# One convolution tap moved from VectorE into TensorE's projection, for four of eight units of a state-space layer

## The chip, the cores and the metric

The kernel runs on one core of a Trainium2 chip. The metric is the device time of one execution in microseconds (us), lower is better. All tensors are float32. A core has TensorE (matrix products, written PE in the rows below, and PEld for its weight loads), VectorE (DVE), ScalarE (ACT), GpSimd (POOL) and SyncE (SP, which issues DMAs here); each runs its own list of instructions in order and waits for the others on semaphores.

## The reference, cut to what matters

The model has four layers, each followed by a sum with its input and a layer norm: a selective state-space layer, a mixture of eight experts, a long convolution by a companion-matrix kernel, and a gated layer with fp4 rounding. Only the first one is touched. Its input x has 4 batches of 1024 positions and 256 channels:

```python
xc = jnp.transpose(x, (0, 2, 1))
xc = jax.lax.conv_general_dilated(xc, conv_w, window_strides=(1,), padding=[(pad, pad)],
                                  feature_group_count=d_model)      # 4 taps per channel, pad = 1
xc = xc + conv_b[None, :, None]
...
proj = xc @ Win + b_in
delta = proj[..., :n]
B_in = proj[..., n:n + inner].reshape(bsz, seq_len, n, -1).mean(axis=-1)
C = proj[..., n + inner:].reshape(bsz, seq_len, n, -1).mean(axis=-1)
A = -jnp.exp(A_log)[None, None, :]
dA = jax.nn.softplus(delta) * A
A_bar = jnp.exp(dA)
...
_, h = jax.lax.associative_scan(combine, (A_bar, B_bar), axis=1)
y = C * h @ Wout + b_out
```

The convolution is one number per channel and tap. A channel's tap times a channel's row of Win is the same product whichever is multiplied first, so xc @ Win can be summed tap by tap.

## The kernel before

The first layer works on eight units of half a batch each: unit u is half h = u // 4 (512 positions) of batch b = u % 4. Channels lie on the 128 partitions, in KT = 2 groups k, so every step on a unit has two pieces of 128x512.

A unit passes these steps, each a function of the code:

- `x_turned(u)` (PE): eight 128x128 transposes of x into two banks of PSUM, in two halves p.
- `x_cols_in(u)` (ACT, L660): copies each half into `xT`, which keeps all units with a margin of zeros.
- `first_taps(u)` (ACT, L672): `xc` = tap 0 times `xT`, plus the bias; one instruction per k.
- `convolve(u)` (DVE, L1371): taps 1, 2 and 3; each tap is two instructions `xc = xT(shifted) * cw + xc`, so six per unit, with a wait after each pair.
- `project(u)` (PE, L996): two matmuls of `w96` (Win with the pairs of B and C already averaged, 96 columns) with `xc`, into the unit's bank.
- `rows_in(u)` (ACT, L681): three copies out of the bank into the rows of delta, B and C.

Then, for each half h of all four batches: `soft_arg(h)` (DVE, L1423), `soft_log(h)` (ACT, L689 and L691, with a table load between), `soft_plus(h)` (DVE, L1429 on), `a_bar(h)` (ACT), `scan(h)` (DVE, up to L1446, which sets `scanC_ready`), and on PE `out_rows(j)` for eight position tiles j (L1026 and L1027), `logits_scan(h)` (L1031) and the layer norm `ln1_in(j)` (DVE).

The order on each engine is written out by hand, and each engine keeps it whatever arrives first. On PE the order from unit 5 on is: x_turned(5), project(1), x_turned(6), logits_in(0), project(2), project(3), x_turned(7), parts_turned, project(4), logits_in(1), project(5), parts_product, then a filler `stay_busy(24)` (24 products of the identity, L930, whose result nobody reads), then out_rows(0), logits_scan(0), project(6), out_rows(1), project(7). parts_turned needs the last columns of unit 7 in `xT`; out_rows(0) needs `scanC_ready`. On ACT it is: x_cols_in and first_taps of units 0 to 5, rows_in(0), rows_in(1), x_cols_in(6), first_taps(6), rows_in(2), rows_in(3), x_cols_in(7), first_taps(7), soft_log(0), rows_in(4), a_bar(0), four copies into `woG` (L722), rows_in(5). On DVE:

```python
convolve(2)
...
convolve(3)
convolve(4)
soft_arg(0)
convolve(5)
soft_plus(0)
convolve(6)
scan(0)
convolve(7)
```

`soft_arg(0)` waits for the first of rows_in(3); `soft_plus(0)` waits for soft_log(0). GpSimd fills constants until 4.5 us and then has nothing until `roots(0)` of the first layer norm, at 58.4 us.

Of the kernel before, what the change touches and what calls it, by code (L numbers as in the profile page):

```python
# [8 lines left out]
ALU = mybir.AluOpType  # L9
# [4 lines left out]
B, L, D = 4, 1024, 256  # L14
TB = L // P
NT = B * TB
KT = D // P
# [3 lines left out]
TAPS = 4  # L21
WIDE = 6 * NS
HL = L // 2
EDGE = TAPS - 2

E = 8
H = 1024
# [39 lines left out]
def build(nc, x, conv_w, conv_b, Win, b_in, Wout, b_out, A_log, gate_w, gate_b, w1, b1, w2, b2,  # L67
          ka, kb, kc, w_gate, w_up, w_down, out):
    ctx = ExitStack()
    with ctx:  # L70
# [28 lines left out]
        W2 = sb("W2", [P, E * HT * D])  # L99
# [35 lines left out]
        at = [0]  # L135
# [12 lines left out]
        at = [0]  # L148
# [4 lines left out]
        s_u, s_v, s_q, s_y = [carve(W1, at, L) for _ in range(4)]  # L153
        assert at[0] <= W1_CUR
        at = [B * KT * (L + 4) + (B - 1) * KT * L]
        assert at[0] <= E * HT * D

        at = [0]
# [120 lines left out]
        def unit_bank(u):  # L279
            return bank(UNIT_BANK[u])  # L280
# [9 lines left out]
        def s(name):  # L290
            if name not in S:
                S[name] = sem(name)
            return S[name]
# [166 lines left out]
        def _(pool):  # L460
# [24 lines left out]
            nc.gpsimd.memset(woG, 0.0).then_inc(s("pool_consts"), 1)  # L485
            nc.gpsimd.memset(vw[:, :, 0:1], 0.0).then_inc(s("pool_consts"), 1)
            nc.gpsimd.memset(zero_rows, 0.0).then_inc(s("rows_zero"), 1)
            def roots(g, var, done, own):

                pool.wait_ge(s(var), g + 1)  # L490
                r, m = own(rstd), own(minus)
                nc.gpsimd.tensor_tensor(r, own(ve), neghalf[:, :], ALU.pow).then_inc(s(var + "_pow"), 1)  # L492
                pool.wait_ge(s(var + "_pow"), 2 * g + 1)
                nc.gpsimd.tensor_tensor(m, r, own(mv[:, :, 0]), ALU.mult).then_inc(s(var + "_pow"), 1)
                pool.wait_ge(s(var + "_pow"), 2 * g + 2)
                nc.gpsimd.tensor_scalar(m, m, -1.0, None, ALU.mult).then_inc(s(done), 1)
# [426 lines left out]
        def _(pe):  # L923
# [8 lines left out]
            def x_turned(u):  # L932
                h, b = u // B, u % B
                pe.wait_ge(s(f"x_in{2 * b + h}"), 16)
                for p in range(2):
                    if u:
                        pe.wait_ge(s("xT_ready"), 2 * u + p - 1)
                    for k in range(KT):
                        for j in range(2):
                            last = nc.tensor.transpose(bank(p)[:, 256 * k + P * j:256 * k + P * j + P],  # L940
                                                       X[:, b * TB + 4 * h + 2 * p + j, k * P:(k + 1) * P], ident[:, :])
                    last.then_inc(s("x_transposed"), 1)
# [18 lines left out]
            def logits_in(h):  # L961
                pe.wait_ge(s("xT_ready"), 2 * B * (h + 1))
                pe.wait_ge(s("gwT_ready"), 2)
                for k in range(KT):
                    for b in range(B):
                        last = nc.tensor.matmul(bank(6 + h)[32 * b:32 * b + 2 * NS, :], gwT[:, k, :],
                                                xT[:, b, k, 1 + HL * h:1 + HL * (h + 1)],
                                                start=(k == 0), stop=False, skip_group_check=True)
                last.then_inc(s("logits_x"), 1)
# [10 lines left out]
            def parts_product():  # L980
# [4 lines left out]
                                         start=(k == 0), stop=(k == KT - 1), skip_group_check=True)  # L985
                last.then_inc(s("woG_done"), 1)

            def project(u):
                h, b = u // B, u % B
                pe.wait_ge(s("convolved"), u + 1)  # L990
                if u == 0:
                    pe.wait_ge(s("w96_ready"), 1)
                if u >= 4:
                    pe.wait_ge(s("rows_in"), 3 * (BANK_BY[u] + 1))
                for k in range(KT):
                    last = nc.tensor.matmul(unit_bank(u)[0:WIDE, :], w96[:, k, :], xc[b][:, k, HL * h:HL * (h + 1)],  # L996
                                            start=(k == 0), stop=(k == KT - 1))
                last.then_inc(s("proj_done"), 1)

            x_turned(0)  # L1000
# [4 lines left out]
            gate_turned()  # L1005
            x_turned(5)
            project(1)
            x_turned(6)
            logits_in(0)
            project(2)  # L1010
            project(3)
# [331 lines left out]
        def _(dve):  # L1343
# [19 lines left out]
            def convolve(u):  # L1363
                h, b = u // B, u % B
                n = HL - h
                own = slice(HL * h, HL * h + n)
                dve.wait_ge(s("first_tap"), KT * (u + 1))
                dve.wait_ge(s("gwT_ready"), 1)
                for tap in range(1, TAPS):
                    for k in range(KT):  # L1370
                        last = V.scalar_tensor_tensor(out=xc[b][:, k, own], in0=xT[:, b, k, HL * h + tap:HL * h + tap + n],  # L1371
                                                      scalar=cw[:, k, tap:tap + 1], in1=xc[b][:, k, own],
                                                      op0=ALU.mult, op1=ALU.add)
                        if tap < TAPS - 1:
                            last.then_inc(s("tap_added"), 1)
                            if k == KT - 1:
                                dve.wait_ge(s("tap_added"), KT * ((TAPS - 2) * u + tap))
                last.then_inc(s("convolved"), 1)

            convolve(0)  # L1380
# [479 lines left out]
```

## Time and profile before

| | |
|---|---|
| three timed runs | 1026.55, 1028.25, 1028.83 us; median 1028.25 us |
| the profiled execution | 1026.3 us, of which the span of the trace is 1024.1 us |
| busy in the span | PE 94%, DVE 61%, POOL 46%, ACT 42% |
| mean granted clock of TensorE | 0.979 of full speed |
| first layer, to the start of project(7)'s rows_in | 0 to 62 us |
| routing of the experts, expert loop, long convolution, last layer | the rest |

Busy time is a share of the whole span; the stage of the change is its first 62 us, in which VectorE has hardly a pause and TensorE several.
### The profile page before, as it was taken

What the parts mean: (1) busy time and instruction counts of PE and PEld (TensorE: products, weight loads), DVE (VectorE), ACT (ScalarE), POOL (GpSimd) and SP (SyncE); (2) the same over time, 40 slices, a digit from 0 to 9 for tenths busy, and PEclk for the clock granted to TensorE, in tenths of its full rate; (3) what the DMA queues carried; (4) which work ended last, traced back from release to release, by engine and by line L of the source; (5) the groups of instructions that cost most, each with busy time, mean ns of one, the idle gap of its engine ahead of it and who ended that gap; (6) DMA issues with size and microseconds to landing.
All of it is one profiled execution on the core that took longest, in us unless ns stands there. A gap on an engine that the chain in (4) does not pass through costs nothing.

```text
span 1024.1 us, 22145 instructions
## 1 busy us (share of the span) xinstructions
PE 963.6 (94%) x6230; PEld 810.2 (79%) x6231; DVE 627.9 (61%) x1819; ACT 427.5 (42%) x1144; POOL 469.8 (46%) x623
## 2 busy tenths in 40 slices
PE   6788889999999999999999999579999999999996
PEld 4436889999999999999999999469776666666664
DVE  6988715555554545454025445341698899999985
ACT  7754634343444444443434343363223333333332
POOL 1032034343434334444343443330268888888873
PEclk9998999999999999999999999879999999999998
DMA  5059855686879889996977755550000000000000
GB/s 176 13 177 359 250 167 161 200 204 198 232 231 258 237 244 270 289 255 191 266 234 208 229 161 153 148 115 2 1 1 17 15 15 15 15 15 15 15 15 26
DMA packets 126029, 148.38 MB, mean 145 GB/s; under 512 B 52560, under 2 KB 104604, under 8 KB 125344
## 3 DMA queue, kind: packets, MB, share of 16 engines
q1 hardware_dynamic: 111288, 128.67, 40.2%
q0 software_dynamic: 13680, 19.05, 9.8%
q8 instruction: 19, 0.31, 0.1%
q10 hardware_dynamic: 1016, 0.14, 0.1%
q14 instruction: 26, 0.21, 0.1%
HBM read 120.19 MB, written 31.84 MB: 148 GB/s over the span
## 4 chain that ended last, share of the span: by engine, by line
PE 82%; DVE 9%; ACT 3%; issue 2%; DMA 1%; POOL 1%; ACTq 0%; POOLq 0%; DVEq 0%; SPq 0%
PE bank L1104 25%; PE bank L1114 24%; PE bank L1272 14%; PE bank L1310 8%; PE bank L1284 2%; DVE W L1371 2%; PE bank L1134 1%; PE bank L1214 1%; PE bank L1203 1%; PE bank L1222 1%; PE bank L930 1%; DMA x_rows<-X,scatter_ids 1%; PE bank L1193 1%; PE bank L1259 1%; PE bank L996 1%
## 5 line engine op out<-in xcount | busy, mean ns | idle before, releaser
L1104 PEld LDWEIGHTS bank<-X,W 128*128 128x128 f32 x2272 | 266.2, 193 | 5.6 <-issue 1.4
L1104 PE MATMUL bank<-X,W 128*128 128x128 f32 x2272 | 267.0, 276 | 1.3 <-ACT X L801 1.2
L1114 PE MATMUL bank<-W,X 128*128 x1136 | 257.0, 379 | 0.7 <-DVE X L1606 0.7
L1114 PEld LDWEIGHTS bank<-W,X 128*128 128x128 f32 x1136 | 210.3, 190 | 26.8 <-issue 1.1
L532 POOL DMA_INDIRECT x_rows<-X,scatter_ids x71 | 114.5, 1613 | 250.8 <-ACT X L806 108.6
L793 ACT ACTIVATE X<-bank,b1T 128x128 f32<-128x128 f32 x568 | 162.2, 369 | 92.0 <-PE bank L1104 90.8
L1606 DVE TENSOR_TENSOR X<-bank,X 128x256 f32<-128x256 f32 x71 | 30.1, 425 | 261.1 <-PE bank L1114 261.1
L1272 PE MATMUL bank<-W 128*128 128x352 f32 x512 | 157.0, 460 | 0.9 <-ACT W L854 0.9
L1595 DVE SCALAR_TENSOR_TENSOR W<-kac,W 128x64 f32<-128x64 f32 x511 | 145.8, 285 | 16.5
L1272 PEld LDWEIGHTS bank<-W 128*128 128x128 f32 x512 | 94.8, 190 | 48.8 <-ACT W L854 1.4
L806 ACT ACTIVATE X<-X 128x256 f32<-128x256 f32 x71 | 36.1, 509 | 204.9 <-DVE X L1606 204.9
L521 POOL DMA_INDIRECT X<-x_rows,gather_ids x72 | 72.9, 1012 | 61.9 <-POOL gather_ids L518 57.3
L594 POOL TENSOR_TENSOR W<-W 128x256 f32<-128x256 f32 (+1 forms) x64 | 79.6, 1244 | 43.3 <-DVE W L1731 43.3
L1310 PE MATMUL bank<-W 128*128 128x256 f32 (+1 forms) x384 | 94.6, 388 | 0.5 <-ACT W L866 0.5
L1310 PEld LDWEIGHTS bank<-W 128*128 128x128 f32 (+1 forms) x384 | 67.8, 189 | 18.3 <-issue 10.6
L890 ACT ACTIVATE X<-X,W (+1 forms) x32 | 19.2, 601 | 125.4 <-POOL W L582 125.4
L580 POOL TENSOR_TENSOR W<-W,neghalf 128x1 f32<-128x1 f32 x64 | 42.4, 663 | 57.1 <-DVE W L1709 57.1
L518 POOL COPY gather_ids<-table_id 128x1 int32 (+1 forms) x72 | 52.2, 725 | 32.8 <-DVE table_id L1580 32.7
L595 POOL TENSOR_TENSOR W<-W 128x256 f32<-128x256 f32 (+1 forms) x64 | 64.2, 1003 | 5.0
L930 PE MATMUL bank<-ident 128*128 128x128 f32 x372 | 47.7, 292 | 17.2 <-ACT X L739 16.5
L930 PEld LDWEIGHTS bank<-ident 128*128 128x128 f32 x372 | 46.7, 208 | 19.6 <-issue 17.2
L492 POOL TENSOR_TENSOR rstd<-ve,neghalf 128x4 f32<-128x4 f32 x16 | 17.4, 1089 | 80.7 <-DVE ve L1487 69.6
(251 smaller groups left out, 1142.1 us busy)
## 6 DMA issues: line engine op xcount, KB each, us to landing
W<-in_L_ffn_w SPq DMA_DIRECT2D x79, 1024.0 KB, 11.9
x_rows<-X SPq DMA_DIRECT2D x16, 512.0 KB, 8.5
X<-in_L_attn_x SPq DMA_DIRECT2D x8, 512.0 KB, 8.8
t_rows<-k_rows SPq DMA_DIRECT2D x4, 1024.0 KB, 9.0
R<-t_rows SPq DMA_DIRECT2D x4, 1024.0 KB
X<-x_rows SPq DMA_DIRECT2D x8, 512.0 KB, 7.5
out<-X SPq DMA_DIRECT2D x32, 128.0 KB, 1.7
v_rows<-W SPq DMA_DIRECT2D x3, 1024.0 KB, 10.5
```

The lines of the kernel that those rows point to most:

```text
L518: nc.gpsimd.tensor_copy(gather_ids[k][:, :], table_id[:, bass.ds(t, 1)]).then_inc(s("gather_copied"), 1)
L521: pool.indirect_dma_start(out=xg[k], out_offset=None, in_=x1_rows, in_offset=bass.IndirectOffsetOnAxis(ap=gather_ids[k][:, :].bitcast(U32) ...
L532: pool.indirect_dma_start(out=x2_rows, in_=y_out[k], in_offset=None, compute_op=ALU.add, out_offset=bass.IndirectOffsetOnAxis(ap=scatter_i ...
L594: link(nc.gpsimd.tensor_tensor(w_, w_, m_, ALU.subtract))
L595: return nc.gpsimd.tensor_tensor(blocks(dst), blocks(w_), scale.unsqueeze(2).broadcast_to([P, nb, FB]), ALU.mult)
L793: last = nc.scalar.activation(hT[k][:, q, :], bank(2 + 2 * k + hb)[:, P * (q % 4):P * (q % 4 + 1)], ACT.Relu, bias=b1T[:, bass.ds(e * HT + ...
L930: nc.tensor.matmul(to[:, 0:P], ident[:, :], ident[:, :], start=True, stop=True)
L1104: last = nc.tensor.matmul(bank(2 + 2 * k + hb)[:, P * q:P * q + P], w1_cur[k][:, kt, (4 * hb + q) * P:(4 * hb + q + 1) * P], xgT[k][:, kt, ...
L1114: last = nc.tensor.matmul(bank(6)[:, 0:D], hT[k][:, q, :], W2[:, bass.ds(e * (HT * D) + q * D, D)], start=(q == 0), stop=(q == HT - 1))
L1272: last = nc.tensor.matmul(psum[m][:, half, 0:FHALF], qxT[k][:, kt, :], wguT[m][:, kt, FHALF * half:FHALF * half + FHALF], start=(kt == 0), ...
L1310: last = nc.tensor.matmul(bank(4 + k)[:, 0:D], hqT[0:w, r, :], wdnT[0:w, r, :], start=(r == 0), stop=(r == FT - 1))
L1595: V.scalar_tensor_tensor(out=vw[:, then, 1:], in0=a_1, scalar=vw[:, now, KD:KD + 1], in1=vw[:, now, 0:KD], op0=ALU.mult, op1=ALU.add).then ...
```

## The change

For units 2, 3, 4 and 5 (`TAPPED`), tap 1 is no longer added by DVE. GpSimd makes a second set of weights once, `w96_tap` = `w96` times tap 1 of each channel, and `tap_product(u)` on PE multiplies it with the shifted columns of `xT` and adds that in the unit's bank, beside project(u). For units 2 and 3 it runs ahead of project(u) and starts the bank; for units 4 and 5 it follows the two matmuls of project(u) and carries the signal `proj_done`.

```diff
+TAPPED = (2, 3, 4, 5)
...
+            pool.wait_ge(s("consts_in"), 16 * 3)
+            pool.wait_ge(s("w96_ready"), 1)
+            for k in range(KT):
+                nc.gpsimd.tensor_scalar(w96_tap[:, k, :], w96[:, k, :], cw[:, k, 1:2], None, ALU.mult).then_inc(s("w96_ready"), 1)
...
+            def tap_product(u, first):
+                h, b = u // B, u % B
+                pe.wait_ge(s("xT_ready"), 2 * u + 2)
+                pe.wait_ge(s("w96_ready"), 1 + KT)
+                for k in range(KT):
+                    last = nc.tensor.matmul(unit_bank(u)[0:WIDE, 0:HL - h], w96_tap[:, k, :], xT[:, b, k, 1 + HL * h:1 + HL * (h + 1) - h],
+                                            start=(first and k == 0), stop=False, skip_group_check=True)
+                return last
...
+                begun = u in TAPPED and h == 0
                 for k in range(KT):
                     last = nc.tensor.matmul(unit_bank(u)[0:WIDE, :], w96[:, k, :], xc[b][:, k, HL * h:HL * (h + 1)],
-                                            start=(k == 0), stop=(k == KT - 1))
+                                            start=(k == 0 and not begun), stop=(k == KT - 1), skip_group_check=True)
+                if u in TAPPED and not begun:
+                    last = tap_product(u, False)
                 last.then_inc(s("proj_done"), 1)
...
             project(1)
+            tap_product(2, True)
             x_turned(6)
+            tap_product(3, True)
             logits_in(0)
...
-                for tap in range(1, TAPS):
+                for tap in range(2 if u in TAPPED else 1, TAPS):
```

On PE, from x_turned(5) to project(3), the order before (L940 is x_turned, L996 project, L966 logits_in; names are bank of PSUM, weights or data):

```order
L940 MATMUL bank0<-ident,X 128x128 x8
L996 MATMUL bank1<-W2,R 96x512 x2
L940 MATMUL bank0<-ident,X 128x128 x8
L966 MATMUL bank3<-W2,R 32x512 x8
L996 MATMUL bank2<-W2,R 96x512 x2
```

and of the change, where L947 is x_turned, L1013 project, L1000 tap_product and L973 logits_in:

```order
L947 MATMUL bank0<-ident,X 128x128 x8
L1013 MATMUL bank1<-W2,R 96x512 x2
L1000 MATMUL bank2<-W2 96x512 x2
L947 MATMUL bank0<-ident,X 128x128 x8
L1000 MATMUL bank2<-W2 96x512 x2
L973 MATMUL bank3<-W2,R 32x512 x8
L1013 MATMUL bank2<-W2,R 96x512 x2
```

Two pairs of matmuls now stand ahead of logits_in(0) and project(2). Further on, from parts_turned's last transposes to out_rows(0), PE had before (L984 parts_product, L930 the filler):

```order
L977 MATMUL bank0<-ident,V_first 128x32 x2
L996 MATMUL bank1<-W2,R 96x512 x2
L966 MATMUL bank3<-W2,R 32x512 x8
L996 MATMUL bank1<-W2,R 96x512 x2
L984 MATMUL bank0<-R 32x32 x8
L930 MATMUL bank0<-ident 128x128 x24
L1026 MATMUL bank0<-V_first,R 128x512
```

and has with the change (L991 parts_product, L937 the filler):

```order
L984 MATMUL bank0<-ident,V_first 128x32 x2
L1013 MATMUL bank1<-W2,R 96x512 x2
L1000 MATMUL bank1<-W2 96x511 x2
L973 MATMUL bank3<-W2,R 32x512 x8
L1013 MATMUL bank1<-W2,R 96x512 x2
L1000 MATMUL bank1<-W2 96x511 x2
L991 MATMUL bank0<-R 32x32 x8
L937 MATMUL bank0<-ident 128x128 x24
L1047 MATMUL bank0<-V_first,R 128x512
```

Two more pairs stand ahead of parts_product, of the filler and of out_rows(0). On DVE, from convolve(3) to soft_plus(0), the change has the same steps with four instructions in place of six in each convolve (L1392):

```order
L1392 SCALAR_TENSOR_TENSOR W1<-W2,R,W1 128x512 x4
L1392 SCALAR_TENSOR_TENSOR W2<-W2,R 128x511 x4
L1444 SCALAR_TENSOR_TENSOR W1<-R 128x512
L1392 SCALAR_TENSOR_TENSOR W2<-W2,R 128x511 x4
L1450 SCALAR_TENSOR_TENSOR W1<-R,W1 128x512
```

The two steps that wait for ScalarE, soft_arg(0) (L1444) and soft_plus(0) (L1450), stand where they stood.

## Rows read from the trace of the kernel before

**Rows 1.** which share of the span each engine is busy, from the page

```profile
PE 963.6 (94%) x6230; PEld 810.2 (79%) x6231; DVE 627.9 (61%) x1819; ACT 427.5 (42%) x1144; POOL 469.8 (46%) x623
```

**Rows 2.** chain of waits, 8 to 66 us; start us, us, what: shares, then pieces

```profile
by line: DVE W L1371 34.6%; PE bank L996 10.3%; PE bank L1027 5.3%; ACT W L672 5.3%; issue 4.8%; ACT R L681 4.7%; ACT L691 4.4%; PE bank L1026 3.8%; PE bank L1031 2.7%; DVE R L1443 2.2%; ACT W L691 2.2%; ACT W L689 2.0%; ACT W L660 1.9%; DV
...
30.95 2.51 PE bank L996 x4
...
40.05 0.64 ACT W L691
...
50.89 0.70 DVE R L1446
...
52.86 2.00 PE bank L1027 x2
54.86 1.55 PE bank L1031 x2
...
59.19 1.05 PE bank L1027 x2
...
62.00 0.69 ACT R L681
```

**Rows 3.** timeline of VectorE; start us, us, line, operation, idle before and releaser; L1389 ends w96

```profile
13.95 0.23 DVE L1389 TENSOR_SCALAR R<-R 128x128 f32<-128x128 f32 x1
...
26.58 8.54 DVE L1371 SCALAR_TENSOR_TENSOR W<-W,R 128x512 f32<-128x512 f32 x12
...
35.63 4.30 DVE L1371 SCALAR_TENSOR_TENSOR W<-W,R 128x511 f32<-128x511 f32 x6
40.71 0.69 DVE L1429 SCALAR_TENSOR_TENSOR W<-R,W 128x512 f32<-128x512 f32 x1 [0.78 <-ACT W L691]
```

**Rows 4.** timeline of TensorE, same columns; L996 project, L940 x_turned, L966 logits_in, L930 filler

```profile
21.07 1.88 PE L996 MATMUL bank<-W,R 128*96 128x512 f32 x4
22.78 1.04 PE L940 MATMUL bank<-ident,X 128*128 128x128 f32 x8
23.75 1.93 PE L966 MATMUL bank<-W,R 128*32 128x512 f32 x16
...
37.16 1.96 PE L996 MATMUL bank<-W,R 128*96 128x512 f32 x4
39.05 1.93 PE L966 MATMUL bank<-W,R 128*32 128x512 f32 x16
...
42.80 0.35 PE L984 MATMUL bank<-R 128*32 128x32 f32 x16
43.08 5.62 PE L930 MATMUL bank<-ident 128*128 128x128 f32 x48
51.72 1.14 PE L1026 MATMUL bank<-V_first,R 64*128 64x512 f32 x4 [3.02 <-DVE R L1446]
```

**Rows 5.** timeline of ScalarE, same columns; L681 rows_in, L660 x_cols_in

```profile
30.23 2.09 ACT L681 ACTIVATE R<-bank,R 32x512 f32<-32x512 f32 x3
33.48 2.08 ACT L681 ACTIVATE R<-bank,R 32x512 f32<-32x512 f32 x3 [1.17 <-PE bank L996]
35.59 1.07 ACT L660 COPY W<-bank 128x508 f32<-128x508 f32 x2
...
45.69 2.09 ACT L681 ACTIVATE R<-bank,R 32x512 f32<-32x512 f32 x3
```

**Rows 6.** timeline of GpSimd, same columns; the nearest operation to the new products

```profile
59.85 0.24 POOL L496 TENSOR_SCALAR minus<-minus 128x4 f32<-128x4 f32 x1
...
73.17 1.19 POOL L496 TENSOR_SCALAR minus<-minus 128x4 f32<-128x4 f32 x1
```

**Rows 7.** stretches: busy us and count per engine, granted clock, DMA share, GB/s

```profile
8.00:11.00 3.00, 3.00 (x15) 2.63 (x15) 1.83 (x4) 2.71 (x5) 0.00 (x0) 1.00 1.10 360
32.00:35.00 3.00, 3.00 (x11) 1.79 (x9) 2.93 (x5) 1.78 (x4) 0.00 (x0) 0.54 0.00 0
53.00:56.00 3.00, 3.00 (x4) 1.25 (x5) 2.96 (x5) 0.00 (x0) 0.00 (x0) 0.50 0.00 0
```

More of the change, by code:

```diff
@@ L155, in build @@
         at = [B * KT * (L + 4) + (B - 1) * KT * L]
+        w96_tap = carve(W2, at, KT, WIDE)
         assert at[0] <= E * HT * D
@@ L1376, in convolve @@
                             if k == KT - 1:
-                                dve.wait_ge(s("tap_added"), KT * ((TAPS - 2) * u + tap))
+                                dve.wait_ge(s("tap_added"), KT * ((TAPS - 2) * u + tap - sum(m <= u for m in TAPPED)))
                 last.then_inc(s("convolved"), 1)
```

## The prediction

> **What bounds the kernel now.** First the shares: TensorE is busy for 94% of the span [rows 1], so whatever starts its long expert loop earlier or later moves the end with it. The change lies ahead of that loop, in the first 62 us, and there the chain of waits is read next. Its shares in that stretch say VectorE's convolve (L1371) 34.6%, project (L996) 10.3% [rows 2]. That looks like a VectorE bound, but the pieces in order say more. The chain goes by project(3) at 30.95 to ScalarE, there through soft_log(0) (L691, 40.05), back to VectorE up to the end of scan(0) (L1446, 50.89), and then to TensorE: L1027 of out_rows(0), L1031 of logits_scan(0), and on to rows_in(7) at 62.00 [rows 2]. So three engines hand over to each other, and it has to be asked at each hand-over who is late once VectorE is faster.
>
> VectorE's own timeline answers the first of these: already now it stands idle for 0.78 us ahead of soft_plus(0) (L1429, 40.71), and ScalarE's L691 ends that wait [rows 3]. ScalarE is as late as VectorE at this point; all VectorE time saved ahead of 40.71 counts only as far as ScalarE's chain gets shorter too.
>
> **What is removed.** Eight instructions of VectorE, two in each of units 2, 3, 4 and 5. Twelve took 8.54 us [rows 3], so 0.71 each, 5.7 us together. All of them stand ahead of soft_plus(0). convolve(5) began at 35.63 [rows 3]; with 5.7 us less VectorE would stand ready for soft_plus(0) long before ScalarE.
>
> **What ScalarE then waits for.** Its order is rows_in(2), rows_in(3), x_cols_in(7), first_taps(7), soft_log(0), all without a gap from 33.48 on. Before, rows_in(2) began at 30.23 when ScalarE came free, and rows_in(3) stood 1.17 us idle until 33.48 for project(3) [rows 5]; project(3) was itself late through VectorE [rows 2]. With the change, project(3) needs no late VectorE result: convolve(2) ends 1.4 us earlier and convolve(3) 2.8. But TensorE has more to do ahead of it. I lay its order out anew from project(1), whose start at 21.07 nothing of the change moves. A pair of matmuls of this shape took 22.78 - 21.07 = 1.71 us, x_turned(6) 23.75 - 22.78 = 0.97, logits_in 39.05 + 1.93 less the overlap with what follows, about 1.9 [rows 4]. Then:
> - tap_product(2) 22.78 to 24.49, x_turned(6) to 25.46, tap_product(3) to 27.17, logits_in(0) to 29.05;
> - project(2) to 30.77, project(3) to 32.48.
>
> rows_in(2) now waits for project(2), to 30.8 in place of 30.23, but rows_in(3) follows at once. A group of three takes 35.59 - 33.48 = 2.11 us [rows 5], so x_cols_in(7) begins at 30.8 + 4.2 = 35.0 in place of 35.59. That is all that is left of 5.7 us at this hand-over: 0.6 us. VectorE gives the rest back in two waits of about 3 us, ahead of soft_arg(0) and of soft_plus(0). From there on ScalarE and VectorE do what they did before, so soft_plus(0) falls at 40.1 and scan(0) ends at 50.89 + 0.70 - 0.58 = 51.0.
>
> **What TensorE does with the 0.6 us.** After x_cols_in(7) it has parts_turned, project(4), the new tap_product(4), logits_in(1), project(5), the new tap_product(5), parts_product and the filler. project(4) began at 37.16 [rows 4], now at 36.6. project(4) with its wait took 39.05 - 37.16 = 1.89; logits_in(1) and project(5) together 42.80 - 39.05 = 3.75; parts_product 43.08 - 42.80 = 0.28; the filler 5.62 [rows 4]. With two new pairs at 1.71: 36.6 + 1.89 + 1.71 + 3.75 + 1.71 + 0.28 + 5.62 = 51.55. The filler used to end 3.02 us before out_rows(0) at 51.72 [rows 4], so that much cover is gone: the two pairs use 3.4 of it. out_rows(0) now starts behind the filler, at about 51.5: 0.2 us earlier than before. rows_in(5), which out_rows(0) needs too, ended at 45.69 + 2.09 = 47.78 [rows 5], 5.0 us behind the start of parts_product at 42.80 [rows 4]; behind the new one at 45.7 the same distance gives 50.7, still ahead of 51.5.
>
> **What the closed gap is worth.** Behind the idle 3.02 us, TensorE's granted clock was 0.50 from 53 to 56 [rows 7], the 1.2 GHz level. There L1027 took 2.00 us, against 1.05 for the same two instructions at 59.19, and L1031 1.55 [rows 2], which at full clock should be about 1.05, the price of L1027's two instructions of the same 512 columns. That is 0.95 + 0.5 = 1.45 us on the path. With TensorE busy until out_rows(0) begins, I expect that stretch at full clock, and the sum is -0.2 - 1.45 = -1.65 us.
>
> Against it stands the pause that remains, from the end of x_turned(7) (32.5 + 1.0) to parts_turned at 36.1, about 2.6 us (parts_turned waits for x_cols_in(7), 35.0 + 1.07 [rows 5]). Before, an idle time like this fell ahead of project(3), and the clock fell inside it: 0.54 in the stretch from 32 to 35 [rows 7], and project(3) took 2.51 in place of 1.71 [rows 2]. If the clock falls behind the new pause, project(4) and tap_product(4) pay, and nothing hides that since the filler now ends last: between 0.8 (as project(3)) and 1.45 (as out_rows(0)). The sum is then -0.85 to -0.2. Both ends are as near, so the forecast is the middle of -1.65 and -0.2, about **-0.9 us**.
>
> **GpSimd's products.** Two TENSOR_SCALAR of 128x96 behind w96, which VectorE finishes at 13.95 + 0.23 = 14.2 us (L1389) [rows 3]. The same operation on a 128x4 tile took 0.24 us alone and 1.19 beside a busy VectorE [rows 6]. The new ones are larger, so an estimate from twice 0.24 to a few us; even at 4 us they are done at 18.2, ahead of 22.78 where they are first needed. Queued behind them is only roots(0), which GpSimd did not reach before 58 us. Cost nothing, in a cover of 4.6 us ahead of tap_product(2).
>
> **A rule of the Trainium skill.** The rows show that transposes alone kept the granted clock at 1.00: from 8 to 11 us, where TensorE did little else than x_turned, the clock stood at 1.00 [rows 7]. The Trainium skill, page "TensorE: Matmul & The Clock Gate", section "Part 4: PE-mode transpose", says that work in transpose mode does not count as busy for the clock. By that rule the x_turned(7) ahead of the pause would be no help, the clock would be low behind it for certain, and the sum would be the -0.2 end or rival 2 below; by the row it is the forecast's middle.
>
> **The rivals.**
> 1. *VectorE is the bound after all and the 5.7 us arrive.* For it speaks its 34.6% of the chain [rows 2]; against it the wait for L691 that is there already [rows 3]. -5.7 us.
> 2. *Slower: the filler becomes the bound.* From the end of x_cols_in(7) (about 36.1) to the end of scan(0) (51.0) TensorE has 14.9 us for work that takes 15.4 at full clock. It decides from there: each us more is paid whole. If project(4) and tap_product(4) run wholly at the low clock, as L1027 did (2.00 for 1.05), they take 3.3 us more, out_rows(0) starts at 54.9, and if the clock does not come back for it either, the whole is 3.1 us slower; with the clock back, +1.7.
> 3. *The clock gains more than once.* The dips of the clock shift with the work; if a second stretch like that at 53 to 56 is spared further on, that is another 1.45, so -3.0 us.
> 4. *Nothing reaches the end*: the change's saving and its costs cancel within 0.2 us, for instance since rows_in(2), which now waits for TensorE, eats the 0.6 us.
>
> **How the numbers follow.** The sum stands against the profiled execution, 1026.3 us (span 1024.1 and 2.2 around it). The timed runs have 1026.55, 1028.25 and 1028.83; the middle of all four is 1027.4, and I take the change from there: 1027.4 - 0.9 = 1026.5. Forecast (1025.7 to 1027.2): 0.62. Rival 1 (1021.7): 0.04. Rival 2 (1029.1 to 1030.5): 0.12. Rival 3 (1024.4): 0.16. Rival 4 (1027.4): 0.06. A measurement of this kernel can tell about 0.2% (2.1 us) from no change. Faster by over that: rivals 1 and 3 and 0.04 of the forecast's edge, 0.24. Slower: rival 2, 0.12. The rest 0.64. The range 1024.4 to 1029.1 leaves out rival 1, most of rival 2 and some of rival 3, under 2 in 10.
>
> **What would show it.** In the new profile: convolve of units 2 to 5 with four instructions of 0.71; VectorE idle near 3 us ahead of soft_arg(0) (released by rows_in) and ahead of soft_plus(0) (released by soft_log(0)); rows_in(2) released by project(2) near 30.8; x_cols_in(7) near 35.0 and the end of scan(0) near 51.0; out_rows(0) right behind the filler with no idle time, and the granted clock high through it. A scan that ends at 48 or less would prove the forecast wrong, and so would a filler that ends after 53; a stretch after out_rows(0) that differs by more than its start does would mean that something outside this reading was moved.

## The result and the profile after

The change took 1022.58 us (median of 22 executions), the kernel before beside it 1027.55 (22 executions): ratio 0.9964, 95% interval 0.9949 to 0.9978. That is 5.0 us by the medians and 3.7 by the ratio (2.3 to 5.2 by its interval), where 0.9 was forecast and 1024.4 was the low end of the range. A second comparison on another chip (e10 below) gave 1021.92 against 1027.88, ratio 0.995 [0.9934, 0.9966]. Single executions of either kernel lie up to 10 us above the rest; medians and ratios are not moved by them.

The profiled span went from 1024.1 to 1019.5 us, so 4.6 less. Another 0.4 us lies outside the span: the two profiled executions took 1026.3 and 1021.34 us, 2.2 and 1.8 more than their spans, and so it is, within 0.1 us, in every execution of the runs below without and with the moved taps. What in the change brings this is not known. Busy times hardly moved. GpSimd has two recorded instructions more than before (623):

```profile
PE 966.2 (95%) x6246; PEld 809.8 (79%) x6247; DVE 622.5 (61%) x1811; ACT 426.9 (42%) x1144; POOL 471.1 (46%) x625
```

**The first stage came as forecast.** VectorE's timeline (start us, us, engine, line, operation, idle before and releaser; L1392 is convolve, L1444 soft_arg(0), L1450 soft_plus(0), L1467 the end of scan(0)), which answers to [rows 3]:

```profile
21.59 2.86 DVE L1392 SCALAR_TENSOR_TENSOR W<-W,R 128x512 f32<-128x512 f32 x4
...
33.09 0.69 DVE L1444 SCALAR_TENSOR_TENSOR W<-R 128x512 f32<-128x512 f32 x1 [2.40 <-ACT R L688]
33.70 2.85 DVE L1392 SCALAR_TENSOR_TENSOR W<-W,R 128x511 f32<-128x511 f32 x4
39.60 0.69 DVE L1450 SCALAR_TENSOR_TENSOR W<-R,W 128x512 f32<-128x512 f32 x1 [3.05 <-ACT W L698]
...
49.78 0.69 DVE L1467 TENSOR_TENSOR R<-R 128x512 f32<-128x512 f32 x1
```

A convolve of four instructions takes 2.86 us, and what VectorE saves goes into the two waits, 2.40 and 3.05 us. scan(0) ends at 50.47, where 51.0 was forecast. ScalarE's timeline, as [rows 5], shows who holds it: rows_in(2) (L688) waits for TensorE's project(2), and x_cols_in(7) (L667) follows at 34.49:

```profile
30.27 4.19 ACT L688 ACTIVATE R<-bank,R 32x512 f32<-32x512 f32 x6 [0.82 <-PE bank L1013]
34.49 1.07 ACT L667 COPY W<-bank 128x508 f32<-128x508 f32 x2
...
61.28 0.68 ACT L688 ACTIVATE R<-bank,R 32x512 f32<-32x512 f32 x1 [1.75 <-PE bank L1013]
```

TensorE's timeline, as [rows 4] (L1013 project, L1000 tap_product, L937 the filler, L1047 and L1048 out_rows(0), L1052 logits_scan(0)):

```profile
35.61 0.27 PE L981 MATMUL bank<-ident,R 64*128 64x64 f32 x1 [2.79 <-ACT W L667]
...
36.05 2.52 PE L1013 MATMUL bank<-W,R 128*96 128x512 f32 x4
38.36 3.06 PE L1000 MATMUL bank<-W 128*96 128x511 f32 x4
41.35 1.94 PE L973 MATMUL bank<-W,R 128*32 128x512 f32 x16
...
47.10 5.62 PE L937 MATMUL bank<-ident 128*128 128x128 f32 x48
52.66 1.13 PE L1047 MATMUL bank<-V_first,R 64*128 64x512 f32 x4
53.71 1.13 PE L1048 MATMUL bank<-X,ident 128*128 128x512 f32 x2
54.68 1.02 PE L1052 MATMUL bank<-R 128*128 128x512 f32 x2
```

The granted clock (the column before the last two; busy us and count of each engine stand ahead of it) was low behind the pause of 2.79 us, and full at out_rows(0), where [rows 7] had 0.50:

```profile
8.00:11.00 3.00, 3.00 (x16) 2.62 (x16) 1.90 (x4) 2.54 (x5) 0.00 (x0) 1.00 1.11 360
...
35.00:38.00 3.00, 2.39 (x7) 1.19 (x8) 1.51 (x3) 2.95 (x6) 0.00 (x0) 0.89 0.00 0
38.00:41.00 3.00, 3.00 (x5) 0.85 (x3) 1.33 (x3) 1.77 (x4) 0.00 (x0) 0.55 0.00 0
53.00:56.00 3.00, 3.00 (x10) 1.04 (x7) 2.78 (x6) 0.00 (x0) 0.00 (x0) 1.00 0.00 0
```

The stage ends, at the start of rows_in(7), at 61.28 in place of 62.00: 0.72 us earlier. That is inside the forecast, but not more than traces of the same first stage differ by, as is shown further down.

**The rest came 60 us further on**, at the start of the expert loop, of which no step of the prediction speaks. There GpSimd copies a list of row numbers (`gather_ids`), and issues an indirect DMA that fetches these rows for TensorE. GpSimd's timeline of the kernel before:

```profile
124.14 0.20 POOL L518 COPY gather_ids<-table_id 128x1 int32<-128x1 int32 x1 [32.75 <-DVE table_id L1580]
126.86 1.41 POOL L521 DMA_INDIRECT X<-x_rows,gather_ids  x1 [2.51 <-issue]
```

and with the change:

```profile
123.43 0.20 POOL L525 COPY gather_ids<-table_id 128x1 int32<-128x1 int32 x1 [32.76 <-DVE table_id L1601]
124.63 1.25 POOL L528 DMA_INDIRECT X<-x_rows,gather_ids  x1 [1.00 <-POOL gather_ids L525]
```

The copy starts 0.71 us earlier, the DMA 2.23. Before, GpSimd stood 2.51 us "for issue": nothing that the trace shows as a result was missing. TensorE waits for these rows. Its timeline of before (L1093 turns the rows, L1104 multiplies with the first expert's weights):

```profile
130.28 0.41 PE L1093 MATMUL bank<-ident,X 128*128 128x128 f32 x2 [2.30 <-DMA X<-x_rows,gather_ids]
131.21 5.46 PE L1104 MATMUL bank<-X,W 128*128 128x128 f32 x32 [0.52 <-ACT X L801]
...
137.54 3.83 PE L1104 MATMUL bank<-X,W 128*128 128x128 f32 x32 [0.65 <-ACT X L801]
```

and of after:

```profile
127.82 0.41 PE L1114 MATMUL bank<-ident,X 128*128 128x128 f32 x2 [0.55 <-DMA X<-x_rows,gather_ids]
128.74 3.84 PE L1125 MATMUL bank<-X,W 128*128 128x128 f32 x32 [0.52 <-ACT X L808]
...
133.45 3.83 PE L1125 MATMUL bank<-X,W 128*128 128x128 f32 x32 [0.65 <-ACT X L808]
```

The wait falls from 2.30 to 0.55 us, and the 32 products behind it from 5.46 to 3.84. The second is the clock. Stretches of before, then of after:

```profile
129.00:132.00 3.00, 1.20 (x5) 0.99 (x6) 0.00 (x0) 0.37 (x1) 1.87 (x3) 0.87 0.30 90
132.00:135.00 3.00, 3.00 (x18) 3.00 (x17) 0.00 (x0) 0.00 (x0) 1.63 (x4) 0.56 0.20 52
```

```profile
129.00:132.00 3.00, 3.00 (x29) 3.00 (x29) 0.00 (x0) 0.00 (x0) 1.82 (x3) 1.00 0.33 90
132.00:135.00 3.00, 2.35 (x21) 2.11 (x20) 0.00 (x0) 1.56 (x6) 1.67 (x4) 1.00 0.44 112
```

So the account of the profiled executions is: -0.72 in the first stage; -2.46 at the first gathered rows (130.28 to 127.82); -4.09 where the second expert product starts (137.54 to 133.45); -4.6 at the end (of the last 0.5, 0.44 is one filler near 670 us, 7.70 us before and 7.26 after). Of 4.6 us, 3.4 arise between the copy of the first row numbers and the second expert product, a stretch of 13.40 us before and 10.02 after.

**The suspicion.** No line of that place is changed. But GpSimd's list is three instructions longer ahead of it (one wait on a semaphore and the two products). And the trace holds DMA packets of a kind that no instruction issues, loads of instructions, in blocks of 8192 or 16384 bytes. In the kernel before, one of 8192 bytes at 124.79 us falls between the copy and the late gather. DMA queues of before, 124 to 125 us (queue, kind: packets, MB, share):

```profile
q14 instruction: 1, 0.01, 1.9%
```

The change has none of 8192 bytes from 118 to 137 us. It has one at 78.68, right behind an instruction of GpSimd that ended at 78.61, where the kernel before has none. GpSimd's timeline, then the DMA queues of after, 78 to 79 us:

```profile
78.38 0.23 POOL L503 TENSOR_SCALAR minus<-minus 128x4 f32<-128x4 f32 x1
```

```profile
q14 instruction: 1, 0.01, 2.3%
```

The trace does not name the engine that a load is for, but all the traces of this case together do. In eight of them (after, e2, e4, e6, e8, e10, e11, e12) the load lies between 76 and 83 us and the gather has no wait. In each it begins 0.03 to 0.08 us behind the end of this same GpSimd instruction, the last one for the fourth layer norm, at 76.64 (e8) as at 82.51 us (e12). In the other six it comes after 120 us, and in five of these (all but e7, where it comes 2.4 us ahead of the copy) the gather's DMA starts 2.05 to 2.19 us after the load begins, whatever the time of the copy.

The Trainium skill, page "Runtime: NRT & Kernel Launch", section "Instruction fetch mechanics", counts 256 instructions to 16 KiB; an estimate by that figure is 128 instructions for 8192 bytes, and e9 below, with a list that is 128 longer, agrees with it. The same section of the Trainium skill says that the cost of crossing into a new block is mostly hidden; the wait of 2.51 us above was not.

The theory then is: GpSimd runs into instructions that are not there yet at its first gather, and moving its list by three instructions takes that point away. The rival: the earlier first stage, by shifting the clock or the weights' DMAs, brought the rest.

### The profile page after: what moved, and what is told of

Read it like the earlier page. It is cut to its first block, busy times and chain, and to the rows that moved or that the text cites. A ratio compares the mean times of both kernels' runs of the same rounds, so it can differ in the third digit from the quotient of the medians.

```text
span 1019.5 us, 22176 instructions
## 1 busy us (share of the span) xinstructions
PE 966.2 (95%) x6246; PEld 809.8 (79%) x6247; DVE 622.5 (61%) x1811; ACT 426.9 (42%) x1144; POOL 471.1 (46%) x625
## 4 chain that ended last, share of the span: by engine, by line
PE 86%; DVE 6%; ACT 3%; DMA 2%; issue 1%; POOL 1%; ACTq 0%; POOLq 0%; DVEq 0%; SPq 0%
PE bank L1125 25%; PE bank L1135 24%; PE bank L1293 14%; PE bank L1331 8%; PE bank L1305 2%; PE bank L1155 1%; PE bank L1235 1%; PE bank L1224 1%; PE bank L1013 1%; PE bank L937 1%; PE bank L1243 1%; PE bank L1000 1%; DMA x_rows<-X,scatter_ids 1%; PE bank L1214 1%; PE bank L1280 1%
## 5 line engine op out<-in xcount | busy, mean ns | idle before, releaser
L937 PE MATMUL bank<-ident 128*128 128x128 f32 x372 | 46.9, 289 | 17.2 <-ACT X L746 16.4
L937 PEld LDWEIGHTS bank<-ident 128*128 128x128 f32 x372 | 45.9, 205 | 19.4 <-issue 16.8
```

The costliest lines, as they stand in the source:

```text
L937: nc.tensor.matmul(to[:, 0:P], ident[:, :], ident[:, :], start=True, stop=True)
```

## The experiments

All ratios are to the kernel before on the same chip, whose medians there were 1027.5 to 1027.9 us.

**e1 and e2: GpSimd's list longer, nothing else.** The kernel before with one, or three, writes of a spare column behind the last constant, where GpSimd has nothing to do. e2:

```diff
+        spare = sb("spare", [P, 3])
...
             nc.gpsimd.memset(zero_rows, 0.0).then_inc(s("rows_zero"), 1)
+            for k in range(3):
+                nc.gpsimd.memset(spare[:, k:k + 1], 0.0)
```

> The kernel before, with one idle instruction (a memset of one column that nobody reads) put into GpSimd's list behind its constants; nothing else is changed. Theory A (where GpSimd's list crosses into a new block of instructions decides): the first gather's DMA is the 70th GpSimd instruction of the span before, and the block begins with it; with one more, the wait ahead of it is the first of the block. That wait begins at about 124.3 us too, so the stall of about 2.5 us ahead of the first gather's DMA stays, and the time is that of before, 1027 us within 0.2%. Theory B (any shift of GpSimd's list, or any new work on it, helps): the stall falls to 1.0 us and the time to 1023 to 1024.

> The kernel before with three such idle instructions, as many as the change adds to GpSimd; no tap is moved, VectorE and TensorE do what they did. Theory A (block of instructions): the first of the new block is now the wait for the placement table, where GpSimd stands idle from 91 us on, so the load of the block is hidden; the wait ahead of the first gather's DMA falls from 2.5 to about 1 us, and the clock of TensorE at the start of the expert loop may be spared too: 1.5 to 3.4 us faster than before, 1023.7 to 1025.7. Theory C (the gain comes from the moved taps and the clock alone): no change, 1027 within 0.2%.

One write: 1027.94 us, ratio 1.0004 [0.9992, 1.0016]. Three: 1022.34, ratio 0.9948 [0.993, 0.9965]. GpSimd's timeline of e1, with the wait as before:

```profile
122.25 0.20 POOL L521 COPY gather_ids<-table_id 128x1 int32<-128x1 int32 x1 [32.76 <-DVE table_id L1583]
125.52 1.25 POOL L524 DMA_INDIRECT X<-x_rows,gather_ids  x1 [3.07 <-issue]
```

and of e2, without it:

```profile
123.87 0.20 POOL L521 COPY gather_ids<-table_id 128x1 int32<-128x1 int32 x1 [32.76 <-DVE table_id L1583]
125.08 1.25 POOL L524 DMA_INDIRECT X<-x_rows,gather_ids  x1 [1.00 <-POOL gather_ids L521]
```

The load of instructions lies at 123.47 in e1 and at 79.09 in e2. Three instructions that do nothing bring the change's whole gain, without any tap moved. The rival falls. The gain is larger than the 1.5 to 3.4 us expected of e2. From the copy to the second expert product it takes 10.0 us in all eight traces with the early load (9.98 to 10.06), against 13.40 before, 14.99 (e1), 14.81 (e5) and 14.61 (e9): so in these four the late load costs 3.4 to 5.0 us there, and the profiled execution of the kernel before is the mildest of the four.

**e6: two writes.** The same with two.

> The kernel before with two idle instructions on GpSimd. The block now begins with the copy of the first row numbers, one instruction behind the wait that ended at 120.4 us. Theory A1 (the load takes about 2 us from when the wait passes): it is done by about 122.5, ahead of the copy's other wait (the table, 124.1), so the stall is gone: 1022 to 1024. Theory A2 (the load is asked for when the wait at 120.4 passes, and stands behind the weights of the first experts in the DMA queues until about 124.8, ready 1.8 us later): the copy itself is late, at about 126.9, and the time is that of before or up to 1 us more: 1027 to 1028.5.

1022.41 us, ratio 0.994 [0.9919, 0.9961]; the load is at 79.58, the idle time ahead of the gather 1.01 us. So the step lies between one and two. The time is one of those expected, but neither account holds, as both had the load asked for at 120 us. What makes the load early at +2 and +3 and late at +0 and +1, by 44 us for one instruction, is not settled: a load at a fixed place of the list would have moved by one instruction only.

**e3: the taps without the longer list.** The change, but VectorE makes the two weight products:

```diff
-            pool.wait_ge(s("consts_in"), 16 * 3)
-            pool.wait_ge(s("w96_ready"), 1)
-            for k in range(KT):
-                nc.gpsimd.tensor_scalar(w96_tap[:, k, :], w96[:, k, :], cw[:, k, 1:2], None, ALU.mult).then_inc(s("w96_ready"), 1)
...
+            dve.wait_ge(s("w96_ready"), 1)
+            for k in range(KT):
+                V.tensor_scalar(w96_tap[:, k, :], w96[:, k, :], cw[:, k, 1:2], None, ALU.mult).then_inc(s("w96_ready"), 1)
```

> The change, but the second set of weights is made by VectorE (two small operations behind w96) in place of GpSimd, so that GpSimd's list is that of before. Theory A: the stall of 2.5 us ahead of the first gather's DMA is back, and only the first stage's gain is left, 0.2 to 1.7 us by the prediction: 1025.5 to 1027. Theory C: the time is that of the change, about 1023.

1025.33 us, ratio 0.9986 [0.997, 1.0001]: most of the gain is gone. The load is late again, at 125.11, but in the profiled execution the copy itself came only at 125.80, 2.37 us later than in the change, so that little of the wait shows (1.20 us in place of 1.00). Of the 2.8 us by which this execution's span (1022.3) is longer than the change's, then, 2.4 arose ahead of the copy and 0.2 from there to the second expert product: this trace shows the load moved back, but not that the load is what lost the gain. The run bounds the taps' own worth badly, too: 2.2 us by the medians, with an interval that reaches 0.

**e10 and e11: the taps' own worth.** The change again, and e2's kernel again, on one chip; both have the longer list.

> The change as it is, beside the kernel before with three idle writes of GpSimd, on one chip. If the taps themselves bring what the forecast's sum says, the change is 0.2 to 1.65 us under that kernel: 1020.9 to 1022.3 with the other at 1022.5. If they bring nothing and the three instructions bring it all, both are equal within 0.5 us, at 1022 to 1023.

> The kernel before with three idle writes of GpSimd and nothing else, again, beside the change on one chip: 1022 to 1023. If the taps bring 0.2 to 1.65 us by themselves, it lies that much over the change; if they bring nothing, within 0.5 us of it.

1021.92 us, ratio 0.995 [0.9934, 0.9966], and 1022.43, ratio 0.9942 [0.9918, 0.9967]. The medians differ by 0.5 us, the ratios by 0.8 us the other way. Most of the 0.5 is the time outside the span: the medians of the spans are 1020.15 (e10) and 1020.25 (e11). The taps by themselves bring nothing that could be told from zero; but as either kernel's twelve executions spread over 4 to 7 us, a gain as small as the forecast's 0.9 is not ruled out.

**e5 and e9: a whole block more.** The change with 125 idle writes: with the three instructions of the change that makes 128, so if a block is 128 instructions, the first gather stands in its block as it did before. In e5 they are queued behind the products:

```diff
+        spare = sb("spare", [P, 125])
...
                 nc.gpsimd.tensor_scalar(w96_tap[:, k, :], w96[:, k, :], cw[:, k, 1:2], None, ALU.mult).then_inc(s("w96_ready"), 1)
+            for k in range(125):
+                nc.gpsimd.memset(spare[:, k:k + 1], 0.0)
```

> The changed kernel with 125 idle instructions (memsets of one column that nobody reads) behind GpSimd's two products. A block of GpSimd's list is taken to be 128 instructions (the loads are 8192 bytes each); 3 + 125 = 128 puts the same instruction at the head of a block as in the kernel before, one block later. Theory A (the edge of a block ahead of the first gather decides): the stall ahead of the first gather's DMA comes back with 1 to 3 us, and with it the time: 1025 to 1027.5. Theory B (any shift or any work on GpSimd helps, or the gain comes from the moved taps): as the change, 1022 to 1023.5.

1031.35 us, ratio 1.003 [1.0006, 1.0054]. The wait is back (`[3.05 <-issue]` ahead of the gather, the load at 130.86), but the run was 4 us slower than that alone could make it. The reason is in VectorE's timeline at 15 us:

```profile
15.75 3.59 DVE L1423 TENSOR_SCALAR R<-R 128x64 f32<-128x64 f32 x1
15.92 3.46 DVE L1424 COPY kac<-R 128x64 f32<-128x64 f32 x1
```

The same two took 0.25 and 0.19 us in the change. Beside them GpSimd wrote its 125 columns without a pause:

```profile
15.68 3.62 POOL L496 MEMSET spare<- 128x1 f32 x125
```

VectorE stood still until GpSimd had finished (19.34 and 19.30 us). The Trainium skill, page "SBUF — State Buffer", section "SBUF: two separate sides", says that a GpSimd instruction and a VectorE instruction in a two-port mode share a pair of ports by an exclusive lock, which the first holds for its whole length while the other is blocked. The rows agree that VectorE was blocked, here through all 125 instructions; no row shows the mode of its two.

So e9 puts the writes ahead of the products, right behind the last constant, where VectorE waits for data (the same two then took 0.26 and 0.19 us):

> The change with 125 idle writes of GpSimd placed ahead of its two products, right behind the last constant, where VectorE still waits for data. GpSimd's list ahead of the first gather is then 128 instructions longer than in the kernel before, one whole block, so that the edge of a block lies at the gather again as it does there. Theory (edge of a block at the gather): the idle time of 2 to 3 us ahead of the first gather's DMA comes back, the first stretch of the expert loop takes over 5 us in place of 3.84, and the time is 1025 to 1027.5, 3 to 5 us over the change. VectorE is not blocked as by the same writes later on: out_rows(0) stays near 52.7. Rival (a GpSimd list that is merely longer helps, whatever its length, or the products themselves do): no idle time there, 1022 to 1023.

1027.39 us, ratio 0.9992 [0.9966, 1.0017]: the change's gain is gone, with every tap still on TensorE. GpSimd:

```profile
125.94 0.20 POOL L528 COPY gather_ids<-table_id 128x1 int32<-128x1 int32 x1 [32.77 <-DVE table_id L1604]
128.81 1.27 POOL L531 DMA_INDIRECT X<-x_rows,gather_ids  x1 [2.66 <-issue]
```

and TensorE:

```profile
131.99 0.66 PE L1117 MATMUL bank<-ident,X 128*128 128x128 f32 x2 [2.21 <-DMA X<-x_rows,gather_ids]
133.17 6.51 PE L1128 MATMUL bank<-X,W 128*128 128x128 f32 x32 [0.52 <-ACT X L811]
```

The wait, the late load (126.70) and the slow products are those of the kernel before. Four of its twelve executions took 1021.9 to 1023.8 us all the same, the others 1026.4 and more; what the four did is not traced. That the list is longer does not help by itself. That 128 more give the old wait back fits the reading that the gather's place in a block of 128 decides; no length between 3 and 128 was run. One expectation missed: out_rows(0) started at 55.15 (59.00 in e5), not near 52.7, since in this execution the clock stood low from 36.4 to 43.2 us, and project(4) and tap_product(4) took 6.5 us. These 2.5 us are not the load's.

**e7: is the load late because it stands behind the weights?** The kernel before, with the second expert's weights issued only once the first gather_ids are there:

```diff
+                if t:
+                    sp.wait_ge(s("gather_copied"), 1)
```

> The kernel before, but SyncE issues the second expert's weights only after GpSimd's first copy of row numbers; GpSimd's list is as before. Half of the traffic that stands between the wait at 120.4 us and the block's arrival at 124.8 is gone. Theory A2: the block arrives about 2.5 us earlier, the stall falls from 2.5 to about 1 us, and the time falls by 1 to 3 us, to 1024 to 1026, unless the second expert's weights come late. Theory A1: the arrival and the time stay, 1027 within 0.2%.

The load came at 121.27 and the wait was gone (1.01 us ahead of the gather). So the weights' transfers bear on when the load comes. That it stands in line behind them is the nearest reading, since in both kernels it comes as their traffic ebbs (their queue's share of the DMA engines' time falls from 99.5% in the microsecond ahead to 67.5% in the load's own before, and from 104.4% to 22.8% here); it is not shown, as the early load of the change came amid full traffic (107.4% from 78 to 79 us). But the time was 1028.35, ratio 0.9999 [0.9978, 1.0021], and not the 1024 to 1026 expected, since now the gathered rows travelled beside the weights: TensorE had them 5.5 us after the start of their DMA instruction, in the change 3.2. TensorE:

```profile
130.37 0.66 PE L1095 MATMUL bank<-ident,X 128*128 128x128 f32 x2 [2.84 <-DMA X<-x_rows,gather_ids]
131.54 6.33 PE L1106 MATMUL bank<-X,W 128*128 128x128 f32 x32 [0.52 <-ACT X L803]
```

One wait was exchanged for another.

**e4, e8 and e12: the filler that now ends last.** In the profile after, out_rows(0) starts behind the filler without idle time, though scan(0) ended 2.2 us earlier. e4 is the change with `stay_busy(15)` in place of 24; e12 is e2's kernel (three idle writes, no tap moved) with the same cut.

```diff
-            stay_busy(24, bank(1))
+            stay_busy(15, bank(1))
```

> The change with 15 in place of 24 products in the filler ahead of out_rows(0). The filler ended 2.2 us behind the end of scan(0) in the changed kernel (52.66 against 50.47). If the filler is what out_rows(0) waits for, its start moves to about 50.6 and the time falls by up to 2.1 us against the change, to about 1021; if the clock falls for the shorter filler, by less than 1; if something else was late, nothing changes.

> The kernel before with three idle writes of GpSimd and the filler ahead of out_rows(0) cut from 24 to 15 products, 2.1 us less; no tap is moved. In executions whose clock is low through project(4) the filler ends last there too, so the cut should bring part of the 1.2 us that it brought to the change: 1021.3 to 1022.0. If the filler only counts with the added tap matmuls ahead of it, as the forecast's cover of 3.0 us says, nothing: 1022.5. If the shorter filler lets the clock fall at out_rows(0), up to 1.45 us slower: 1024. If the taps bring something by themselves, this stays 0.2 to 1.65 us over the change with the same shorter filler, which took 1021.3.

e4: 1021.33 us, ratio 0.9938 [0.9921, 0.9955], the lowest median here, 1.25 us under the change and 0.6 under its repeat (e10); out_rows(0) starts at 50.78 in place of 52.66. The interval overlaps theirs, so the step is not certain. e12: 1023.41, ratio 0.9952 [0.9936, 0.9967], 1.0 above e11 where up to 1.2 less was expected, so no help of the cut is seen without the added products. The profiled execution, the slowest of the twelve (1025.68), shows what can happen: TensorE then stands idle for 5 us and works at half clock behind it.

```profile
54.23 2.08 PE L1029 MATMUL bank<-V_first,R 64*128 64x512 f32 x4 [5.04 <-DVE R L1449]
56.24 2.07 PE L1030 MATMUL bank<-X,ident 128*128 128x512 f32 x2
```

```profile
53.00:56.00 3.00, 1.76 (x4) 0.53 (x4) 2.90 (x6) 0.00 (x0) 0.00 (x0) 0.50 0.00 0
```

So the taps may be worth something as real work for TensorE in the place of filler; the intervals of e4 and e12 overlap, and it is not shown. e8 moved logits_in(0) behind project(3) in e4's kernel, so that project(2) and rows_in(2) come earlier:

```diff
-            logits_in(0)
             project(2)
             project(3)
+            logits_in(0)
```

> The change with 15 products in the filler, and logits_in(0) moved on TensorE from ahead of project(2) to behind project(3). rows_in(2) stood idle for 0.82 us in the changed kernel, released by project(2) at 30.27. If that wait is what sets the chain to soft_plus(0) and scan(0), the chain moves up by 0.8 us and the time falls by as much against the run with the short filler, to about 1020.5. If it was covered, the same time as there, 1021.3.

1021.65 us, ratio 0.9925 [0.9897, 0.9953]: the same as e4 within what can be told; out_rows(0) at 50.63 against 50.78 (in an execution of 1032.17 us, which lost its time further on).

## Why the prediction was right and wrong

- **VectorE's 5.7 us go into two waits of about 3 us**: held (2.40 and 3.05 us).
- **ScalarE's chain gets 0.6 us shorter**: held, and a little more. rows_in(2) at 30.27 (30.8 forecast), x_cols_in(7) at 34.49 (35.0), soft_plus(0) at 39.60 (40.1), end of scan(0) at 50.47 (51.0).
- **The filler ends last, out_rows(0) follows at 51.5**: right in kind, 1.2 us off. It started at 52.66, since the case "the clock falls behind the new pause" came: project(4) with its wait took 38.36 - 36.05 = 2.31 us in place of 1.89, tap_product(4) 41.35 - 38.36 = 2.99 in place of 1.71, so 1.7 together against bounds of 0.8 to 1.45.
- **The closed gap is worth 1.45 us**: measured 1.66 in the two profiled executions. From out_rows(0) to the next project it takes 55.53 - 52.66 = 2.87 us, before 56.25 - 51.72 = 4.53. But it belongs to these executions, not to the kernels. Of six traces with the first stage of the kernel before (before, e1, e2, e6, e7, e11), five take 2.88 us there as well; the low clock at out_rows(0) is in the one alone that the prediction was worked out from. In e2 the low clock fell on project(4), and the 3.02 us of idle time ahead of out_rows(0) were gone too:

```profile
38.66 3.73 PE L999 MATMUL bank<-W,R 128*96 128x512 f32 x4
...
47.53 5.62 PE L933 MATMUL bank<-ident 128*128 128x128 f32 x48
53.08 1.13 PE L1029 MATMUL bank<-V_first,R 64*128 64x512 f32 x4
54.14 1.12 PE L1030 MATMUL bank<-X,ident 128*128 128x512 f32 x2
```

  In these six traces rows_in(7) starts anywhere from 60.09 (e1) to 62.17 us (e6), with the change at 61.28 and 61.30 (e10). So the 0.72 us of the two profiles lie within what traces of one and the same first stage differ by, and that they come near the forecast's 0.9, the middle between two cases, is luck.
- **The rule of the Trainium skill** (page "TensorE: Matmul & The Clock Gate", section "Part 4: PE-mode transpose") would have the clock low behind the pause for certain, and it was low. That does not decide for it: from 8 to 11 us, with little else than transposes, the granted clock of the change was 1.00 again, as in [rows 7], and the pause of 2.79 us alone can have done it.
- **"GpSimd's products ... Cost nothing": this is the step that failed.** Their time was indeed hidden (two of 0.55 us at 14.3 us). But they and their wait made GpSimd's list three instructions longer, and that changed when GpSimd's instructions for the first gather arrive: at 78.68 us in place of 124.79. It was taken that an engine's instructions are always there when it wants them. e2 shows the size of that step alone, 5 us by the medians; e9 takes it away again with the taps left in.
- **Rivals.** Rival 1 (-5.7) gives about the time that came, 1021.7, by a mechanism that did not happen: scan(0) came 1.1 us earlier, not 5.7. Rival 3 (a second stretch of low clock is spared) is nearest in kind, since 1.6 of the 4.6 us are just that; but the cause, the gather's wait, stood in no rival. The prediction's last sentence, that a stretch behind out_rows(0) which differs by more than its start would point outside this reading, is what led to it.

What stays open: why the block of instructions comes at 77 to 83 us with one list and only at 121 to 131 with the other; whether other engines lose time in the same way was not tried.

## What to carry to other kernels

A change that adds instructions on an engine can move the moment at which later instructions of that engine are loaded (seen here on GpSimd); compare the whole trace, and where a stretch far away gains or loses with "issue" as the releaser, look for a load of instructions beside it. Before an effect of some microseconds is put down to the work that was moved, run the old kernel with as many idle instructions on the same engine: here that control took all of the gain. A gap or a clock dip read from one execution is not yet a property of the kernel; look at the same place in a second trace before it is made a term of the sum.

## What the runs showed of the hardware that was not expected

- The loads of GpSimd's instructions seen here are 8192 bytes each and can be waited for: 2.5 us (before), 3.1 (e1 and e5), 2.7 (e9) ahead of the first gather, against 1.00 without. The gather's DMA starts 2.05 to 2.19 us after such a load begins. With the low clock that followed, such a wait cost 3.4 to 5.0 us up to the second expert product, and 5 us of the whole (e2).
- When such a load comes depends on the weights' DMAs: with one expert's weights held back it came at 121.27 in place of 124.79 (e7).
- 125 small writes of GpSimd in a row held up two VectorE instructions of 0.25 and 0.19 us for 3.6 and 3.5 us (e5).
- A wait of 2.3 us of TensorE was followed by 32 products in 5.46 us at a clock of 0.56, against 3.84 at 1.00 behind a wait of 0.55: the clock added 1.6 us to a wait that was itself 1.75 longer.
